# A block of attention and experts on eight cores: the tail in another order, a fifth bank, and a shorter comparison of experts

## The edit

The earlier element's wbc products 3 to 7 leave the last slot and are spread over the tail, which now begins with a projection and the last value products; its down products come after the projection of the last element, two before the gate and up products and two within them (after blocks 3 and 6). Gate, up and wbc products of the tail go round five banks instead of four. The outputs of the earlier element are made by ScalarE in the second half of the gate products instead of the first. VectorE takes the statistics of the earlier element's down products behind the choice of groups. The comparison of experts writes "greater" for all pairs and then writes "greater or equal" over the pairs below the diagonal alone, in eight smaller instructions (the largest has 256 values of each partition, the others 16 to 64); the product with a triangle of ones and the maximum are gone.

```diff
--- before.py
+++ after.py
@@ -42,7 +42,7 @@
     [("tq", 5), ("tk", 5), ("gate", 1), ("up", 1), ("ty", 3), ("gate", 2), ("up", 2)],
     [("tq", 6), ("tk", 6), ("gate", 3), ("up", 3), ("ty", 4), ("gate", 4), ("up", 4), ("gate", 5), ("up", 5)],
     [("tq", 7), ("tk", 7), ("gate", 6), ("up", 6), ("ty", 5), ("wT", 0), ("gate", 7), ("up", 7), ("gate", 8), ("up", 8)],
-    [("wbc", 0), ("wbc", 1), ("wbc", 2), ("ty", 6)] + [("wbc", i) for i in range(3, 8)],
+    [("ty", 6), ("wbc", 0), ("wbc", 1), ("wbc", 2)],
 ]
 LAST_SLOT = []
 for slots, before in ((FIRST_SLOTS, False), (SECOND_SLOTS, True), ([LAST_SLOT], True)):
@@ -54,10 +54,12 @@
 
 RING = 4
 ALL_PIECES = [(-1, *p) for p in PROLOGUE] + [(t, *p) for t in SLOTS for slot in SLOTS[t] for p in slot]
+ALL_PIECES += [(1, "wbc", i) for i in range(3, 8)]
 RING_END = len(ALL_PIECES)
 
 PROJ_SLOT = 1
 LATE_TURN = 0
+EARLIER_DOWN = (3, 6)
 EARLIER_OUT = 5
 LATE_W = 6
 LATE_WEIGH = 8
@@ -414,7 +416,7 @@
 
         N_QK = 2 * 2 * NT
         N_V = 2 * NT
-        ROUTE_STEPS = 17
+        ROUTE_STEPS = 16
 
         N_S = 3 * H
 
@@ -449,7 +451,7 @@
         block = ctx.enter_context(nc.Block())
 
 
-        LATE_BANKS = [ps_s[0][0], ps_s[0][1], ps_w[(RING_END - 2) % RING], ps_w[(RING_END - 1) % RING]]
+        LATE_BANKS = [ps_s[0][0], ps_s[0][1], ps_w[(RING_END - 2) % RING], ps_w[(RING_END - 1) % RING], ps_s[1][0]]
         LATE_ORDER = [(kind, 0, i) for i in range(NB) for kind in ("gate", "up")]
         LATE_ORDER += [(kind, 1, i) for i in range(LATE_WEIGH) for kind in ("gate", "up")]
         LATE_ORDER += [("wbc", 0, i) for i in range(NB - 1)]
@@ -859,12 +861,12 @@
                     if i == LATE_TURN:
                         late_evacuated(1)
                         late_tanh_scores(1)
-                    if 0 <= i - EARLIER_OUT < NT:
-                        earlier_output(i - EARLIER_OUT)
                 for i in range(NB):
                     if i == LATE_W:
                         late_weights_turned()
                     late_silus(1, i)
+                    if 0 <= i - EARLIER_OUT < NT:
+                        earlier_output(i - EARLIER_OUT)
 
             prologue()
             iteration(0)
@@ -1097,7 +1099,6 @@
                 def earlier_down(m):
 
                     if m == 0:
-                        pe.wait_ge(yT_ready, nth(B - 1, 0, PAIRS, PAIRS - 2))
                         pe.wait_ge(up_used, nth(B - 1, -1, NB, 0))
                         pe.wait_ge(wbc_used, nth(B - 1, -1, NB - 1, NB - 2))
                     for b in range(NB):
@@ -1108,8 +1109,8 @@
                 def late_project(m, blocks):
 
                     for b in blocks:
-                        if b == HD // P - 1:
-                            pe.wait_ge(yT_ready, nth(B - 1, 0, H // 2, H // 2 - 1))
+                        if b >= HD // P - 2:
+                            pe.wait_ge(yT_ready, nth(B - 1, 0, H // 2, b))
                         last = pe.matmul(LATE_PROJ_BANKS[m][:, 0:P], yT[:, b, m * P:(m + 1) * P],
                                          wp[:, b, :], start=(b == 0), stop=(b == HD // P - 1))
                     return last
@@ -1171,22 +1172,27 @@
                     return last
 
                 LAST = HD // P - 1
-                earlier_down(0)
                 pe.wait_ge(exp_ready, nth(B - 1, 0, N_S, N_S - 3))
                 late_project(0, range(LAST))
                 piece(B, "pv", H - 2)
                 piece(B, "pv", H - 1)
+                piece(1, "wbc", 3)
+                piece(1, "wbc", 4)
                 late_project(1, range(LAST))
                 pe.wait_ge(exp_ready, nth(B - 1, 0, N_S, N_S - 1))
                 turn_y(B, -1, PAIRS - 1, LATE_TURN_BANKS[0])
+                piece(1, "wbc", 5)
+                piece(1, "wbc", 6)
                 late_project(0, [LAST])
                 late_project(1, [LAST]).then_inc(late_proj, 1)
+                piece(1, "wbc", 7)
+                pe.wait_ge(wbc_used, nth(B - 1, -1, NB - 1, NB - 2))
                 for m in range(HALF, NT):
                     last = late_project(m, range(LAST + 1))
                 last.then_inc(late_proj, 1)
+                earlier_down(0)
+                late_turn(0)
                 earlier_down(1)
-                late_turn(0)
-                earlier_down(2)
                 late_scores(0)
                 pe.wait_ge(late_lo, 1)
                 pe.wait_ge(late_out, late_nth("lna_1"))
@@ -1195,8 +1201,12 @@
                     late_gate_up("up", 0, i)
                     if i == LATE_TURN:
                         late_turn(1)
-                        earlier_down(3).then_inc(down_ready, 1)
+                    if i == LATE_TURN + 1:
                         late_scores(1)
+                    if i in EARLIER_DOWN:
+                        last = earlier_down(2 + EARLIER_DOWN.index(i))
+                        if i == EARLIER_DOWN[-1]:
+                            last.then_inc(down_ready, 1)
                 pe.wait_ge(late_lo, 2)
                 for i in range(NB):
                     if i == LATE_W:
@@ -1504,16 +1514,30 @@
                 e2 = r_bi[:, :].rearrange("p (n e) -> p n e", e=E)
                 other = e2.unsqueeze(2).to_broadcast([P, NT, E, E])
                 own = e2.unsqueeze(3).to_broadcast([P, NT, E, E])
-                dve.tensor_tensor(r_ea[:, :, :, :], other, own, ALU.is_gt)
-                return other, own
-
-            def route_experts(t, off, chain, other, own):
+                chain(dve.tensor_tensor(r_ea[:, :, :, :], other, own, ALU.is_gt))
+
+            def route_experts(t, off, chain):
 
                 r_ea, r_eb = compared(t)
-                chain(dve.tensor_tensor(r_eb[:, :, :, :], other, own, ALU.is_ge))
-                chain(dve.tensor_tensor(r_eb[:, :, :, :], r_eb[:, :, :, :],
-                                        ones_tri[:, :, :].unsqueeze(1).to_broadcast([P, NT, E, E]), ALU.mult))
-                chain(dve.tensor_tensor(r_ea[:, :, :, :], r_ea[:, :, :, :], r_eb[:, :, :, :], ALU.max))
+                e2 = r_bi[:, :].rearrange("p (n e) -> p n e", e=E)
+                whole = r_ea[:, :, :, :]
+
+                def below(first, later, at, steps):
+
+                    out = bass.AP(whole.tensor, whole.offset + at, [list(whole.ap[0]), [E * E, NT], *steps])
+                    return dve.tensor_tensor(out, first, later, ALU.is_ge)
+
+                n = E
+                while n > 2:
+                    half = n // 2
+                    for c in range(0, E, n):
+                        last = below(e2[:, :, c:c + half].unsqueeze(2).to_broadcast([P, NT, half, half]),
+                                     e2[:, :, c + half:c + n].unsqueeze(3).to_broadcast([P, NT, half, half]),
+                                     (c + half) * E + c, [[E, half], [1, half]])
+                    n = half
+                twos = e2.rearrange("p n (c s) -> p n c s", s=2)
+                last = below(twos[:, :, :, 0], twos[:, :, :, 1], E, [[2 * E + 2, E // 2]])
+                chain(last)
                 chain(dve.tensor_reduce(r_ek[:, :], r_ea[:, :, :, :].rearrange("p n e k -> p (n e) k"), AX_X, ALU.add))
 
             def route_weights(t, off, chain):
@@ -1661,8 +1685,8 @@
                     if t == 1 and m == 3:
                         route_groups(t, -1, chain)
                     if t == 1 and m == 4:
-                        other, own = route_compare(t, -1, chain)
-                        route_experts(t, -1, chain, other, own)
+                        route_compare(t, -1, chain)
+                        route_experts(t, -1, chain)
 
             def late_statistics(name, src):
 
@@ -1753,6 +1777,8 @@
 
                 normalise_head(B, -1, H - 2)
                 normalise_head(B, -1, H - 1)
+                for i in range(3, NB - 1):
+                    piece(1, "wbc", i)
                 late_attention_stats(0)
                 late_residual(0)
                 late_attention_stats(1)
@@ -1760,17 +1786,17 @@
                 late_residual(1)
                 late_low(0)
                 late_apply("ln2_1", half_rows(normed_last, 1), half_rows(x1_last, 1))
-                chain = route_chain(B, -1, {1: (0, 2), 3: (0, 3), 5: (0, 4), 7: (0, 5), 9: (0, 6), 11: (0, 8), 12: (1, 0),
-                                            13: (1, 1), 14: (1, 2), 16: (1, 3)})
                 late_times_up(0, 0)
+                late_times_up(0, 1)
                 late_low(1)
+                chain = route_chain(B, -1, {1: (0, 3), 3: (0, 4), 5: (0, 5), 7: (0, 6), 9: (0, 7), 10: (0, 8), 11: (1, 0), 12: (1, 1),
+                                            13: (1, 2), 15: (1, 3)})
+                late_times_up(0, 2)
+                route_groups(B, -1, chain)
                 dve.wait_ge(down_ready, nth(B - 1, -1, 1, 0))
                 ln_statistics("lno", tiles(EARLIER_BANK), B - 1, -1)
-                late_times_up(0, 1)
-                route_groups(B, -1, chain)
-                other, own = route_compare(B, -1, chain)
```

(4 more changed lines are left out.)

## The computation

```python
# x: (16, 512, 128); 16 heads of 64; 16 experts of width 64 in 4 groups, and one shared expert of 128
def attn(x):
    q, k, v = heads(x @ Wq), heads(x @ Wk), heads(x @ Wv)
    q, k = rmsnorm(q), rmsnorm(k)
    gate = softplus(einsum('bthd,hd->bht', k, unit(u)) / 8)
    scores = q @ k.T / 8 - dist * omega_eff * gate      # causal
    return (softmax(scores) @ v).reshape(B, T, 1024) @ Wproj

def ffn(x):
    scores = sigmoid(x @ router_weight.T)
    sc = scores + e_bias
    # the 2 best of 4 groups, by the sum of each one's two best experts; others are set to 0
    masked = where(kept_group, sc, 0.0)
    _, tidx = top_k(masked, 4)                           # ties go to the lower index
    tw = 2.5 * normalised(scores at tidx)
    h = silu(x @ gate_w[e].T) * (x @ up_w[e].T)          # all experts
    return sum_e(combine[e] * (h @ down_w[e].T)) + shared(x)

x = x + layernorm(attn(layernorm(x)))
x = x + layernorm(ffn(layernorm(x)))
```

## Baseline

| what | us |
|---|---|
| median of 3 runs (range) | 278.28 (278.22 to 279.71) |
| the profiled execution | 278.59 |
| span of its slowest core (core 4) | 276.8 |
| spans of its other cores | 272.6 to 276.6 |
| TensorE busy | 238.4 (86%) |
| VectorE busy | 182.6 (66%) |
| ScalarE busy | 142.0 (51%) |
| GpSimd busy | 49.1 (18%) |

### Profiler output for the unedited kernel

One profiled execution on the slowest core, in us unless ns is written; L12 is line 12 of the kernel. 1 busy time (PEld: TensorE's weight loads), 2 busy tenths in 40 slices (PEclk: granted clock), 3 DMA queues, 4 the chain that ended last, 5 costly groups with the idle time before them and its releaser, 6 DMA issues.

```text
span 276.8 us, 6643 instructions; the slowest of 8 cores (272.6 to 276.8 us)
## 1 busy us (share of the span) xinstructions
PE 238.4 (86%) x2675; PEld 195.6 (71%) x2675; DVE 182.6 (66%) x488; ACT 142.0 (51%) x309; POOL 49.1 (18%) x110
## 2 busy tenths in 40 slices
PE   0395789975999998999999899988998899996993
PEld 0264457763768876777997686775875889995893
DVE  2689945679655496955447986798367126499734
ACT  2375858671488768559717767553652020262200
POOL 2274002230022012102201420220202003131012
PEclk9999979999799999999999999999999798888888
DMA  6598001000000000000000000000000000001001
GB/s 141 145 302 208 9 4 38 2 2 0 2 0 5 2 4 0 2 2 2 2 0 4 0 2 4 0 2 2 0 2 4 0 2 0 2 0 38 4 0 38
DMA packets 5550, 6.76 MB, mean 24 GB/s; under 512 B 1200, under 2 KB 3632, under 8 KB 5520
## 3 DMA queue, kind: packets, MB, share of 16 engines
q1 hardware_dynamic: 5168, 6.06, 7.9%
q10 hardware_dynamic: 352, 0.28, 0.6%
HBM read 5.82 MB, written 0.52 MB: 23 GB/s over the span
## 4 chain that ended last, share of the span: by engine, by line
PE 54%; DVE 25%; ACT 8%; issue 6%; DMA 3%; POOL 1%; SPq 0%; POOLq 0%; DVEq 0%; ACTq 0%
PE ps_scores L933 11%; PE ps_work L964 11%; PE ps_work L905 5%; PE ps_work L1104 4%; PE ps_work L907 4%; PE ps_work L906 4%; DVE qk L1390 3%; PE ps_scores L941 3%; DMA hT<-in_Wq 3%; DVE q_lo L1365 3%; PE ps_work L1045 3%; ACT probs L676 2%; DVE ssq L1379 2%; PE ps_work L1169 2%; PE ps_scores L1113 2%
## 5 line engine op out<-in xcount | busy, mean ns | idle before, releaser
L676 ACT ACTIVATE probs<-ps_scores 128x384 f32<-128x384 f32 (+1 forms) x96 | 43.8, 539 | 38.3 <-PE ps_scores L941 38.3
L567 POOL TENSOR_SCALAR_AFFINE_SELECT probs<-probs 128x384 f32<-128x384 f32 x64 | 24.3, 413 | 136.7 <-ACT probs L676 136.7
L964 PE MATMUL ps_work<-v,probs 128*64 128x66 f32 x1280 | 41.1, 223 | 0.2 <-DVE v L1583 0.2
L964 PEld LDWEIGHTS ps_work<-v,probs 128*64 128x64 f32 x1280 | 38.7, 138 | 3.0 <-issue 2.4
L905 PE MATMUL ps_work<-w_lo,xT_hi 128*128 128x512 f32 x48 | 23.3, 484 | 11.2 <-DVE xT_lo L1569 3.2
L933 PE MATMUL ps_scores<-q_lo,k_hi 64*128 64x256 f32 (+2 forms) x128 | 29.4, 455 | 1.7 <-ACT probs L676 1.1
L1379 DVE TENSOR_REDUCE ssq<-sq 128x8 f32<-128x512 f32 x32 | 21.6, 681 | 10.2 <-ACT sq L738 9.8
L1365 DVE SCALAR_TENSOR_TENSOR q_lo<-ps_work,wqk,q_hi 128x512 fp32r<-128x512 f32 x16 | 12.0, 747 | 21.8 <-ACT q_hi L686 21.8
L738 ACT ACTIVATE sq<-ps_work 128x512 f32<-128x512 f32 x32 | 19.5, 610 | 9.6 <-DVE ssq L1379 5.7
L933 PE MATMUL ps_scores<-q_hi,k_lo 64*128 64x256 f32 (+2 forms) x128 | 21.5, 330 | 0.0
L933 PE MATMUL ps_scores<-q_hi,k_hi 64*128 64x256 f32 (+2 forms) x128 | 21.4, 327 | 0.0
(11 more groups left out here) (216 smaller groups left out, 491.4 us busy)
## 6 DMA issues: line engine op xcount, KB each, us to landing
hT<-in_gate_up_T SPq DMA_DIRECT2D x3, 256.0 KB, 7.3
dn<-in_down_T SPq DMA_DIRECT2D x1, 576.0 KB, 9.3
xin<-in_x SPq DMA_DIRECT2D x2, 256.0 KB, 2.9
hT<-in_Wk SPq DMA_DIRECT2D x2, 256.0 KB, 6.9
hT<-in_Wq SPq DMA_DIRECT2D x2, 256.0 KB, 8.4
probs<-in_WkT SPq DMA_DIRECT2D x1, 512.0 KB, 8.6
hT<-in_Wv SPq DMA_DIRECT2D x2, 256.0 KB, 9.2
wp<-in_Wproj SPq DMA_DIRECT2D x1, 512.0 KB, 9.5
```

The source lines that it names most:

```text
L567: last = pool.affine_select(out=v, in_=v, compare_op=ALU.is_ge, fill=0.0, base=0, pattern=[[0, len(cols)], [1, P]], channel_multiplier=-1)
L676: act.activation(pr[2 * (m % 2) + b][:, c0:c0 + n], ps_s[(3 * m + k) % 2][b][:, skipped:skipped + n], ACT.Exp).then_inc(exp_ready, 1)
L964: last = pe.matmul(y[rows_, i * P:i * P + VW], pr[h % 4][:, at:at + P // 2], vg[g][:, j, c:c + VW], start=(j == 0), stop=(j == i))
```

## Expected

TensorE was to bound up to the first gate and up products, VectorE's routing chain until the weighing, then TensorE; 4.1 us at the front plus 0.8, perhaps halved, start the weighing about 4.4 us earlier: 274.0 us, range 272.3 to 276.2.

## Timing with the edit

Faster: a run takes 3.0% less time than it did.

| | us |
|---|---|
| before, median | 278.28 |
| after, median | 270.67 |
| ratio after to before, 95% interval | 0.9703 (0.9659 to 0.9747) |
| predicted | 274.0 (272.3 to 276.2) |
| spans of the cores, before | 272.6 to 276.8 |

The times are medians of all executions, and the ratios leave out executions in which the cores of a die were held at a lower clock than the others.

The account below looks back on a forecast made before the run.

Parts of the forecast that it names:

- Waits at the front: Front of the tail, TensorE: 1.98 us idle, 1.2 us wbc waiting, 0.5 us turned-output waiting go; a new wait costs 0.8 us.
- wait for the turned outputs: TensorE in the tail: work covers the wait for the last turned outputs, giving 0.5 us.
- the new wait for the last weighing: Projection of the second half needs the last wbc product's bank, so that weighing must end first; costs 0.8 us.
- the waiting of the wbc products: Front of the tail: wbc products wait for VectorE's weighing, which holds the ring; about 1.2 us was to go.
- The slow stretch: Down products behind TensorE's idle time: 3.77 us against 2.58 later, so 1.2 us of slow matmuls was to go.
- The order of the down products gives nothing itself: First half's gate and up products: two down blocks of 2.58 us move within, so the early gain shrinks back to 4.1 us.
- The routing chain: VectorE before the weighing: 3.5 us go, about 1.4 and 1.3 us come; gives 0.8 us, waits may take half.
- The sum of the comparison: Routing chain on VectorE: instructions of 1.22, 1.64 and 0.68 us go, 3.5 us; eight small ones come, about 1.4 us.
- Behind the weighing "hardly changes": After the weighing, which begins about 4.4 us earlier, what follows was to hardly change.
- The strongest way to a slower kernel: Comparison starts no earlier, tied to silus behind down products, and busier TensorE's clock falls: 280 us; slower by over 0.5%: 0.03.

## Afterwards

### Why the prediction was wrong

The change was forecast to give 4.3 us (278.3 to 274.0 us) and gave 7.6 (to 270.7 us; 8.1 in the tail, counted on each core from the end of its last scores). **The main cause of the gain is that TensorE no longer stands idle at the front of the tail**: the new order alone, with the old comparison and without the fifth bank, made the tail 5.45 us shorter and the kernel 4.6 us faster (273.3 against 278.0 us; as a ratio 1.2%, with an interval of 0.5 to 1.9%). About half of the 5.45 us was not the waiting itself but the clock which the waiting lowered: with 12 useless matmuls put into the gap of the old kernel, and every wait left in, the granted clock stayed at 1.00 instead of 0.50 and the tail became 2.76 us shorter. In the new order the shorter comparison gave a further 2.10 us of the tail, and the fifth bank 0.58.

Step by step:

- **Waits at the front: three right, one too large.** TensorE's idle time of 1.98 us went, its wait for the turned outputs fell by 0.48 us (0.5 predicted), and the new wait for the last weighing is 0.78 us (0.8 predicted). But the waiting of the wbc products was to give 1.2 us, and the five of them took 2.30 us before and 1.93 us in three groups after, 0.4 us less.
- **The slow stretch: the term that failed.** The prediction put 1.2 us on it, from down products that took 3.77 us and later 2.58, on the slowest core. But that core ran its later products at a granted clock of 0.81, so the 2.58 us were no measure of full clock, and the projection behind them, also slow, was left out. On another core of the same profile the down products took 4.18 us against 2.17 and the projection 2.53 against 1.73: 2.8 us, where the kernel with the filled gap gained 2.69 at the end of the projection and 2.76 at the end. That is 1.6 us more than predicted. The gain at the last product of the first half (5.94 us) passed the predicted 4.1 us by 1.84, although the wbc products gave 0.8 us less than forecast; so about 1 us came from the rest of the stretch, in pieces that no run tried alone.
- **"The order of the down products gives nothing itself": right for the time.** With them put back where they stood against the gate products, the changed kernel took 270.5 us instead of 270.7, within its uncertainty, and its tail was 0.38 us shorter.
- **The routing chain: 0.8 us predicted, of which waits might take half; 1.7 us measured.** The comparison became 2.7 us shorter (2.1 predicted), and its start fell back by 1.75 us against the gate products, behind the statistics put ahead of it (1.3 predicted). What was missing is the end of the chain, 0.7 us: in the old kernel TensorE waited 2.0 to 2.2 us during the comparison, fell to half clock on seven of eight cores, and delivered the next gate and up products late.
- **The sum of the comparison was near by luck.** It counted the product with the triangle at 1.64 us, but this holds 0.95 us of a collision with an addition on GpSimd; on a core where the addition fell elsewhere the product took 0.69 us. The edit does not remove the collision, the new order does: with the shorter comparison alone the addition fell on the eight small instructions, which took 2.20 us instead of 1.24.
- **The comparison was taken as a sum of its instructions.** Put into the old kernel alone it gave no time that can be measured (277.4 against 278.0 us), though it had become 1.7 us shorter: VectorE then waited for TensorE, which was at half clock. In the new order the same edit gave 2.1 us of the tail. The parts of this change are worth more together than one by one.
- **Behind the weighing "hardly changes": 0.5 us.** With four banks instead of five the changed kernel's tail was 0.6 us longer, part of it ahead of the weighing. The prediction gave the bank nothing.
- The strongest way to a slower kernel did not come: the comparison starts 4.2 us earlier, and the clock was granted higher, not lower.

The prediction named where the time would go and had three of four waits to a tenth. It missed because it priced the clock from one core, and in one of the two places where it falls.

### What to carry to other kernels

When TensorE waits, price the wait and the slower clock behind it: take the same product at full and at low clock, on a core whose reference is itself at 1.00, and count everything that runs until the clock is back. A gap between two engines is best filled with work whose inputs are ready, and only then is it worth shortening VectorE's chain; a shorter chain in front of a slow TensorE gave no time that could be measured here. Look at all cores, not at the slowest alone: eight cores ran the same instructions, and the differences between them (a clock that held or fell, a collision with GpSimd that came or not) are experiments already made.

### What the runs showed of the hardware that was not expected

- **A short gap can cost as much again in clock.** 1.98 us of idle time, behind 2.3 us of wbc products that TensorE could issue only at VectorE's pace, was followed by several microseconds at 0.50 on all eight cores. In the comparison of experts gaps of 2.0 to 2.2 us had the same effect on seven of the eight cores of before, and on five in the same kernel with the first gap filled; gaps of 1.5 to 1.6 us had it on five cores in one kernel and on two in another, gaps of 1.4 us on six, and after gaps of 1.1 to 1.2 us no core fell. So the length of the gap alone does not decide.
- **What half clock costs depends on the place.** At the front, where TensorE sets the pace, 2.76 us. In the comparison cores that fell began the weighing 0.6 to 1.3 us behind those that held their clock (four kernels, one of which shows VectorE waiting for the slow products), up to 1.8 us where the stretch lasted longer, and only 0.3 us in the changed kernel with its down products ahead of the gate products.
- **A GpSimd addition of 1.28 us over two SBUF tensors lengthened a VectorE instruction with two SBUF inputs by 0.97 us**, from 1.22 to 2.19. The new order undid this without intending it: the unchanged comparison fell from 6.77 to 5.48 us, 1.0 of the 1.3 us by this. Where the VectorE instruction had begun 0.14 us earlier, the addition itself took 2.20 us.
- **Two cores of before (4 and 5) ran at a granted clock of 0.81 from 225 us to the end**, apart from stretches at 0.50, while the two others of their die were at 1.00 outside the stretches told above. In the profile of after none did. The Trainium skill, "TensorE: Matmul & The Clock Gate", section "Seeing it yourself", describes a current limit that takes a whole die to 13/16 of the clock; 13/16 is 0.81, but here two cores of four had it. What sets it was not tried.
